# A step's extra matmuls moved between the values and the second half of its score tiles

## The chip, the cores and the metric

The kernel runs on one core of a Trainium2 chip. The metric is the device time of one execution in microseconds (us), the median of several runs. TensorE does the matmuls (PE, and PEld for its weight loads), ScalarE (ACT) the exponentials, VectorE (DVE) the row maxima, GpSimd (POOL) splits of numbers into two parts, and SyncE's queue (SP) the transfers.

## The reference, cut to what matters

Four sequences of 1024 tokens, 256 wide, go through one block: a modulated layer norm, 16-head attention (16 numbers a head), a residual, a second layer norm, and a gated recurrence over the four sequences.

```python
h = _layernorm(x) * (1 + ca) + sa
scores = einsum('bhqd,bhkd->bhqk', Q, K) / sqrt(dk)
probs = softmax(scores)                    # 1024 x 1024 for each of 16 heads, 4 sequences
combined = probs * where(arange(L) == 0, 0.5, 1.0)
x = x + ga * (einsum('bhqk,bhkd->bhqd', combined, V) @ Wo.T + bo)
h = _layernorm(x) * (1 + cb) + sb
for xt in h:                               # over the 4 sequences, c is 1024 x 256
    c = sigmoid(xt@wf.T + c@uf.T + bf) * c + sigmoid(xt@wi.T + c@ui.T + bi) * tanh(xt@wc.T + c@uc.T + bc)
x = x + gb * tanh(h @ wo.T + c @ uo.T + bo)
```

## The kernel before, in words

A **phase** works on the attention of one sequence, in 64 **steps**. A step is one pair of heads and one tile of 128 keys; eight steps make a group (`KT` = 8). The step's own work is:

- four **transposed tiles** (`scoresT<-stack`, line 469, `exponents`): keys by queries, the row maximum already taken off. ScalarE makes the exponentials of each (line 705) into `probs`. The four banks `scoresT0` to `scoresT3` go round in an order called the ring.
- four **score tiles** (`scores<-stack`, line 446, `max_scores`): queries by keys, of a later group (13 steps ahead), used only for the row maximum that VectorE takes of each (line 824). Three banks, `scores0` to `scores2`, are used in turn, so a score tile can be written only when the maximum of the tile three places before it has been read.
- the **values** (`acc<-probs,v_now`, line 488, `weigh_values`): eight matmul instructions that weigh the values with the exponentials of two steps before.

The two tiles of a pair belong to the two heads, which lie on different rows of the array.

Between these the kernel lays the dense work of the neighbouring sequences, one **fill** in most steps (`fill`, planned in `Phase.of_steps`): transposes of normalised or attended tokens (`hT`, `h2T`, `oT`, lines 522 and 549 for `norm`), one small transpose of the split maxima (`maxT`, line 552), projections of six matmuls of 512 columns or twelve of 256 (`qk`, `v`, `wo`, `pre`, and `gate` for the second sequence's phase), and of twelve matmuls of 512 columns (`gate` in the two phases after it). A fill writes a bank of the ring, and an engine must read it out before the ring comes to that bank again: ScalarE for `maxT`, `oT`, `hT`, `h2T`, `qk` and `gate`, VectorE for `norm`, `v`, `wo` and `pre`. In the last 13 steps of the last phase no score tiles are left, and the fills take the score banks instead (`late`). The four phases hold 31, 60, 60 and 33 fills that share the ring.

TensorE runs the instructions in the written order. Before, a step with no fill behind the step ahead of it is: four transposed tiles, two score tiles, values, two score tiles, fill if it has one. A step that follows a fill is: two transposed tiles, two score tiles, values, two transposed tiles, two score tiles, fill. ScalarE and VectorE follow their own written order: `exponentials` and then the fill's `evacuate` on ScalarE, four `maximum` and then `evacuate` on VectorE. Layer-norm work and gate sums of VectorE stand behind these. So the order around the change is written out by hand; only waits on semaphores delay it.

Of the kernel before, what the change touches and what calls it, by code (L numbers as in the profile page):

```python
# [86 lines left out]
def chunk_of(hp):  # L87
    return max(0, hp - 4)
# [7 lines left out]
class Phase:  # L96
# [8 lines left out]
    def __init__(self, b, base, split_base, qkv, post, plan=None):  # L105
        self.b, self.base, self.split_base, self.qkv, self.post = b, base, split_base, qkv, post
        self.by_turns = plan is not None
        self.plan = self.of_steps() if plan is None else plan
        self.order, n = {}, [0, 0]
        for _, name, k in self.plan:  # L110
            self.order[name, k] = tuple(n)
            n[name in BY_ACT] += 1
        self.size = tuple(n)
        self.places = [self.place(n) for n in range(len(self.plan))] if self.by_turns else []

        late = [(name, k) for i, name, k in self.plan if i is not None and not maxima_run(self, i)]
        self.late = late
        self.ring = self.turn_of_banks()
        self.features = [(name, k) for _, name, k in self.plan if name in FEATURES]
        self.at = {step: (name, k) for step, name, k in self.plan}  # L120

    def of_steps(self):
        free = [i for i in range(STEPS) if i % KT not in (2, 4)]
# [26 lines left out]
    def turn_of_banks(self):  # L150

        if self.by_turns:
            return []
        at = {i: (name, k) for i, name, k in self.plan}
        ring = []
        for i in range(STEPS):
            ring += [4 * i + n for n in range(4)]
            if i in at and at[i] not in self.late:
                ring.append(at[i])
        assert all(isinstance(user, int) for user in ring[-TURNS:])  # L160
        return ring

    def in_a_row(self, i):

        return i - 1 not in self.at or self.at[i - 1] in self.late

    def turn(self, user):

# [60 lines left out]
def maxima_run(ph, i):  # L229

    return ph.qkv or i < STEPS - LEAD


def wait_past(eng, sem, value):

    if not isinstance(value, int) or value > 0:
        eng.wait_ge(sem, value)


def adaln_layer(nc, x, w_all, cols_in, rows_in, cT, wmod_in, pieces, x1_spill, pre_spill, out):  # L240
    ctx = ExitStack()
    with ctx:
# [189 lines left out]
        def _(pe):  # L432
# [27 lines left out]
            def exponents(ph, i, n):  # L460

                hp, kt = divmod(i, KT)
                slot = hp % RING
                h, qh = T_ORDER[n]
                if (kt, n) == (0, 0):

                    pe.wait_ge(max_loaded, 32 * (GROUPS * ph.b + hp + 1))

                mm(take_turn(ph, 4 * i + n)[:, :], k_of(slot, h)[0:ROWS, kt * P:(kt + 1) * P],  # L469
                   q_of(slot, h)[0:ROWS, qh * HALF:(qh + 1) * HALF], start=True, stop=True).then_inc(scoresT_full, 1)  # L470

            def weigh_values(ph, i):

                step = STEPS * ph.b + i - LAG
                hp, kt = divmod((i - LAG) % STEPS, KT)

                pe.wait_ge(exp_done, 4 * step + 4)
                if kt == 0:

                    wait_past(pe, acc_used, GROUPS * ph.b + hp)  # L480

                    pe.wait_ge(v_in[chunk_of(hp)], 16 * (ph.b + 1))
                for h in range(2):
                    for qh in range(2):
                        j = 32 * (2 * h + qh)
                        head = 2 * hp + h

                        one = mm(acc[j:j + 32, :], v_now[:, kt, head * VW:head * VW + 32],  # L488
                                 probs[:, step % (LAG + 1), h, qh * HALF:(qh + 1) * HALF],
                                 start=(kt == 0), stop=(kt == KT - 1))  # L490
                one.then_inc(pv_done, 1)
# [138 lines left out]
            def steps(ph, prior):  # L630


                for i in range(STEPS):
                    for n in range(4 if ph.in_a_row(i) else 2):
                        exponents(ph, i, n)
                    if maxima_run(ph, i):
                        for n in (0, 1):
                            max_scores(ph, i, n)
                    if prior or i >= LAG:
                        weigh_values(ph, i)  # L640
                    if not ph.in_a_row(i):
                        for n in (2, 3):
                            exponents(ph, i, n)
                    if maxima_run(ph, i):
                        for n in (2, 3):
                            max_scores(ph, i, n)
                    if i in ph.at:
                        fill(ph, *ph.at[i])

            pe.wait_ge(consts, 1)  # L650
# [11 lines left out]
            for i in range(STEPS - LEAD, STEPS):  # L662
# [3 lines left out]
                if m < len(before.plan) - 1:  # L666
                    _, name, k = before.plan[m]
# [26 lines left out]
        def _(act):  # L694
            run = nc.scalar.activation

            def exponentials(ph, i, tiles):
                step = STEPS * ph.b + i

                wait_past(act, pv_done, step - LAG)  # L700
                for n in tiles:
                    h, qh = T_ORDER[n]
                    m = 4 * i + n
                    act.wait_ge(scoresT_full, 4 * STEPS * ph.b + m + 1)
                    run(probs[:, step % (LAG + 1), h, qh * HALF:(qh + 1) * HALF], scoresT[ph.turn(m)[0]],  # L705
                        ACT.Exp).then_inc(exp_done, 1)

            def evacuate_output(ph, k):
                act.wait_ge(pv_done, STEPS * ph.b + KT * k)
                nc.scalar.copy(o_raw[:, :], acc[:, :]).then_inc(acc_used, 1)  # L710
# [58 lines left out]
            def steps(ph, prior):  # L769
                for i in range(STEPS):  # L770
                    first_tiles = 4 if ph.in_a_row(i) else 2
                    exponentials(ph, i, range(first_tiles))
                    if i % KT == LAG - 1 and (prior or i >= KT):
                        evacuate_output(ph, i // KT)
                    exponentials(ph, i, range(first_tiles, 4))
                    if i in ph.at:
                        evacuate(ph, *ph.at[i])

            act.wait_ge(c_in, 16)
# [35 lines left out]
        def _(dve):  # L815
            v = nc.vector

            def maximum(ph, i, n):
                hp, kt = divmod(i + LEAD, KT)
                m = 4 * i + n  # L820
                h, kh = S_ORDER[n]
                dve.wait_ge(scores_full, 4 * (STEPS * ph.b + LEAD) + m + 1)
                col = (TT * h + kt) * 2 + kh
                v.tensor_reduce(max_half[:, hp % 2, col:col + 1], scores[m % BANKS][:, :], AX.X,  # L824
                                ALU.max).then_inc(scores_used, 1)
# [189 lines left out]
            def steps(ph):  # L1015
                for i in range(STEPS):
                    hp, kt = divmod(i, KT)
                    of_next = ph.qkv or hp < GROUPS - 1
                    if kt == 3 and of_next:
                        split_maxima(ph, hp, 0)  # L1020
                    if maxima_run(ph, i):
                        for n in range(4):
                            maximum(ph, i, n)
                    if i in ph.at:
                        evacuate(ph, *ph.at[i])

                    if ph.qkv and i == 4:
                        dve.wait_ge(xn_in, 16 * (ph.b + 1))
                    if ph.qkv and 4 <= i < 8:
                        norm_stats(0, xn, [2 * (i - 4), 2 * (i - 4) + 1])  # L1030
                    if ph.qkv and i in (8, 9):
                        norm_moments(0, ph.b + 1, i - 8)
                    if ph.qkv and i in NORM1_APPLY:
                        norm_apply(0, ph.b + 1, xn, pair_of_tiles(i, NORM1_APPLY))

                    if ph.post and i in NORM2_STATS:
                        stats_after_attention(ph, NORM2_STATS.index(i))
                    if ph.post and i in NORM2_MOMENTS:
                        norm_moments(1, ph.b - 1, NORM2_MOMENTS.index(i))
                    if ph.post and i in NORM2_APPLY:  # L1040
                        if ph.qkv:
                            dve.wait_ge(act_read, ph.read("hT", 3))
                        norm_apply(1, ph.b - 1, x1, pair_of_tiles(i, NORM2_APPLY))
                    name, k = ph.at.get(i - 1, (None, 0))
                    if name == "gate" and k % 3 == 0:
                        keep_cell(ph, k // 3)
                    if name == "gate" and k % 3 == 2:
                        sum_gates(ph, k // 3)
# [53 lines left out]
            for i in range(STEPS - LEAD, STEPS):  # L1102
# [7 lines left out]
                _, name, k = before.plan[BESIDE_SCORES + min(i - (STEPS - LEAD), 7)]  # L1110
# [433 lines left out]
```

## Time and profile before

| | us |
|---|---|
| median of 3 runs | 1058.58 (1057.39 to 1060.41) |
| the profiled execution, its own time | 1056.78 |
| its span, first to last instruction | 1054.9 |
| TensorE busy | 1002.5 |
| VectorE busy | 828.0 |
| ScalarE busy | 654.4 |
| mean granted TensorE clock, share of full speed | 0.978 |

The span is what the rows below are cut from; the profiled execution's own time is 1.9 us more. Busy time of TensorE counts a matmul from its start to its modelled end, so short waits can lie inside it.

### The profile page before, as it was taken

To read this page: it belongs to the slowest core of one execution; us is meant where nothing else is said; L and a number is where in the kernel's file an instruction comes from. 1 tells how busy PE (TensorE), PEld (TensorE's weight loads), DVE (VectorE), ACT (ScalarE), POOL (GpSimd) and SP (SyncE) were. 2 spreads that over 40 slices of the span, in tenths; PEclk is the share of its full clock that TensorE was granted. 3 is DMA by queue.
4 is the path that set the end of the run, shared out by engine and by line. 5 is a ranking of instruction groups with operands and counts; after the bars stand their busy time and mean duration, and the time that the engine had idled before them with its cause. 6 is when DMAs were issued, how large, how long until landed. Compare 5 with 4: busy or idle time off the path is not lost.

```text
span 1054.9 us, 16565 instructions
## 1 busy us (share of the span) xinstructions
PE 1002.5 (95%) x5840; PEld 501.8 (48%) x5840; DVE 828.0 (78%) x1524; ACT 654.4 (62%) x1231; POOL 297.1 (28%) x414
## 2 busy tenths in 40 slices
PE   5899999999999999999999999999999999999893
PEld 4654344433344444454354454555444335554782
DVE  6588977898899888787898887676788996621578
ACT  3106777677777767767777767555676776556142
POOL 4114443255243432000444413020341112101600
PEclk9967999999999999999999999999999999999997
DMA  6824124121412331121512421021212110001604
GB/s 248 192 79 85 36 70 132 35 77 45 122 32 68 92 116 32 46 69 44 117 31 72 147 76 58 7 71 36 77 32 72 32 32 2 11 32 56 233 1 160
DMA packets 58147, 78.56 MB, mean 74 GB/s; under 512 B 20817, under 2 KB 39121, under 8 KB 57041
## 3 DMA queue, kind: packets, MB, share of 16 engines
q1 hardware_dynamic: 57872, 77.11, 25.1%
q8 instruction: 47, 0.77, 0.3%
q10 hardware_dynamic: 192, 0.39, 0.2%
q14 instruction: 36, 0.29, 0.1%
HBM read 44.97 MB, written 27.26 MB: 68 GB/s over the span
## 4 chain that ended last, share of the span: by engine, by line
PE 86%; DVE 10%; issue 1%; ACT 1%; DMA 1%; SPq 0%; DVEq 0%; ACTq 0%
PE acc L488 23%; PE scoresT L469 18%; PE scores L446 16%; DVE max_half L824 6%; PE scoresT L503 5%; PE scoresT L505 4%; PE scoresT L504 4%; PE scoresT L513 2%; PE scoresT L522 2%; PE scoresT L515 2%; PE scoresT L514 2%; PE scoresT L549 2%; PE scores L503 1%; PE scores L505 1%; PE scores L504 1%
## 5 line engine op out<-in xcount | busy, mean ns | idle before, releaser
L824 DVE TENSOR_REDUCE max_half<-scores 128x1 f32<-128x512 f32 x1024 | 645.5, 684 | 137.9 <-PE scores L446 136.7
L705 ACT ACTIVATE probs<-scoresT 128x512 f32<-128x512 f32 x1024 | 546.0, 600 | 190.1 <-PE scoresT L469 188.8
L446 PE MATMUL scores<-stack 48*128 48x512 f32 x1024 | 287.9, 440 | 15.0 <-DVE max_half L824 12.2
L488 PE MATMUL acc<-probs,v_now 128*32 128x512 f32 x2048 | 273.4, 606 | 0.0
L469 PE MATMUL scoresT<-stack 51*128 51x512 f32 x1024 | 264.4, 479 | 2.3 <-ACT probs L705 1.9
L469 PEld LDWEIGHTS scoresT<-stack 51*128 51x128 f32 x1024 | 107.3, 186 | 219.9 <-ACT probs L705 184.7
L446 PEld LDWEIGHTS scores<-stack 48*128 48x128 f32 x1024 | 138.7, 189 | 122.0 <-DVE max_half L824 109.0
L1287 POOL TENSOR_SCALAR max_parts<-neg_max 128x16 bf16<-128x16 f32 x31 | 6.4, 206 | 283.6 <-DVE neg_max L833 279.2
L488 PEld LDWEIGHTS acc<-probs,v_now 128*32 128x32 f32 x2048 | 40.7, 108 | 78.7 <-issue 47.0
L503 PE MATMUL scoresT<-f_hi,w_hi 128*128 128x512 f32 x134 | 59.6, 445 | 5.1 <-DVE f_lo L892 5.1
L505 PE MATMUL scoresT<-f_hi,w_lo 128*128 128x512 f32 x134 | 53.5, 399 | 0.0
L504 PE MATMUL scoresT<-f_lo,w_hi 128*128 128x512 f32 x134 | 53.4, 398 | 0.0
L766 ACT ACTIVATE gates<-scoresT,cols 128x512 f32<-128x512 f32 x24 | 16.5, 689 | 55.7 <-PE scoresT L505 55.7
L513 PE MATMUL scoresT<-w_hi,f_hi 128*128 128x256 f32 x160 | 48.1, 301 | 0.0
L1175 POOL TENSOR_TENSOR f_lo<-whole,f_hi 128x512 fp32r<-128x512 f32 x36 | 46.1, 1280 | 3.0
L514 PE MATMUL scoresT<-w_lo,f_hi 128*128 128x256 f32 x160 | 44.5, 278 | 0.0
L1164 POOL TENSOR_SCALAR parts<-whole 128x512 fp32r<-128x512 f32 x28 | 17.4, 621 | 96.2 <-ACT whole L747 90.1
L515 PE MATMUL scoresT<-w_hi,f_lo 128*128 128x256 f32 x160 | 44.4, 277 | 0.0
L1173 POOL TENSOR_SCALAR f_hi<-whole 128x512 fp32r<-128x512 f32 x36 | 22.3, 621 | 71.8 <-ACT whole L738 49.5
L747 ACT ACTIVATE whole<-scoresT,cols 128x512 f32<-128x512 f32 x31 | 21.4, 689 | 32.9 <-PE scoresT L505 32.9
L503 PEld LDWEIGHTS scoresT<-f_hi,w_hi 128*128 128x128 f32 x134 | 25.5, 190 | 28.0 <-issue 19.4
L1166 POOL TENSOR_TENSOR parts<-whole,parts 128x512 fp32r<-128x512 f32 x28 | 35.9, 1283 | 2.3
(220 smaller groups left out, 972.8 us busy)
## 6 DMA issues: line engine op xcount, KB each, us to landing
stack<-halves SPq DMA_DIRECT2D x378, 64.0 KB, 2.8
halves<-parts SPq DMA_DIRECT2D x32, 512.0 KB, 2.9
x<-in_x SPq DMA_DIRECT2D x4, 1024.0 KB, 7.7
xn<-in_x SPq DMA_DIRECT2D x3, 1024.0 KB, 5.9
x_spill<-x SPq DMA_DIRECT2D x3, 1024.0 KB, 4.4
pre_spill<-attn SPq DMA_DIRECT2D x12, 256.0 KB, 2.0
stack<-pre_spill SPq DMA_DIRECT2D x3, 1024.0 KB, 7.4
probs<-x_spill SPq DMA_DIRECT2D x12, 256.0 KB, 10.2
```

The source lines that it names most:

```text
L446: mm(scores[m % BANKS][:, :], q_of(slot, h)[0:STACK, kt * P:(kt + 1) * P], k_of(slot, h)[0:STACK, kh * HALF:(kh + 1) * HALF], start=True, ...
L469: mm(take_turn(ph, 4 * i + n)[:, :], k_of(slot, h)[0:ROWS, kt * P:(kt + 1) * P], q_of(slot, h)[0:ROWS, qh * HALF:(qh + 1) * HALF], start=T ...
L488: one = mm(acc[j:j + 32, :], v_now[:, kt, head * VW:head * VW + 32], probs[:, step % (LAG + 1), h, qh * HALF:(qh + 1) * HALF], start=(kt = ...
L503: mm(dst, w1, hi[:, dt, :], start=begin, stop=False)
L504: mm(dst, w1, lo[:, dt, :], start=False, stop=False)
L505: one = mm(dst, w2, hi[:, dt, :], start=False, stop=end)
L513: mm(by_token(dst)[:, c, :], f_hi[:, dt, t], w_hi[:, u, dt, :], start=(dt == 0), stop=False)
L514: mm(by_token(dst)[:, c, :], f_hi[:, dt, t], w_lo[:, u, dt, :], start=False, stop=False)
L515: one = mm(by_token(dst)[:, c, :], f_lo[:, dt, t], w_hi[:, u, dt, :], start=False, stop=(dt == DT - 1))
L705: run(probs[:, step % (LAG + 1), h, qh * HALF:(qh + 1) * HALF], scoresT[ph.turn(m)[0]], ACT.Exp).then_inc(exp_done, 1)
L824: v.tensor_reduce(max_half[:, hp % 2, col:col + 1], scores[m % BANKS][:, :], AX.X, ALU.max).then_inc(scores_used, 1)
L1175: g.tensor_tensor(f_lo[:, dt, half], whole[:, k % 2, :], f_hi[:, dt, half].bitcast(F32), ALU.subtract).then_inc(split_features, 1)
```

## The change: the fill in the middle of its step

In a step whose fill shares the ring, the fill now stands directly behind the values, ahead of the second pair of transposed tiles and the second pair of score tiles. The ring has the fill's turn between the step's second and third transposed tile. ScalarE and VectorE follow: the fill is read out between the first and the second pair of exponentials, or between the first and the second pair of maxima. A step with such a fill, and the step behind one, are written in the split form (two, two, values, two, two). Late fills stay where they were. Every instruction remains, with the same shape; only order and banks change.

```diff
     def turn_of_banks(self):
...
         for i in range(STEPS):
-            ring += [4 * i + n for n in range(4)]
-            if i in at and at[i] not in self.late:
-                ring.append(at[i])
+            ring += [4 * i, 4 * i + 1]
+            if self.shares_ring(i):
+                ring.append(self.at[i])
+            ring += [4 * i + 2, 4 * i + 3]
...
+    def shares_ring(self, i):
+
+        return i in self.at and self.at[i] not in self.late
+
     def in_a_row(self, i):
 
-        return i - 1 not in self.at or self.at[i - 1] in self.late
+        return not self.shares_ring(i) and not self.shares_ring(i - 1)
...
                     if prior or i >= LAG:
                         weigh_values(ph, i)
+                    if ph.shares_ring(i):
+                        fill(ph, *ph.at[i])
                     if not ph.in_a_row(i):
                         for n in (2, 3):
                             exponents(ph, i, n)
                     if maxima_run(ph, i):
                         for n in (2, 3):
                             max_scores(ph, i, n)
-                    if i in ph.at:
+                    if i in ph.at and not ph.shares_ring(i):
                         fill(ph, *ph.at[i])
...
                         evacuate_output(ph, i // KT)
+                    if ph.shares_ring(i):
+                        evacuate(ph, *ph.at[i])
                     exponentials(ph, i, range(first_tiles, 4))
-                    if i in ph.at:
+                    if i in ph.at and not ph.shares_ring(i):
                         evacuate(ph, *ph.at[i])
...
+                    ahead = 2 if ph.shares_ring(i) else 4
                     if maxima_run(ph, i):
-                        for n in range(4):
+                        for n in range(ahead):
                             maximum(ph, i, n)
                     if i in ph.at:
                         evacuate(ph, *ph.at[i])
+                    if maxima_run(ph, i):
+                        for n in range(ahead, 4):
+                            maximum(ph, i, n)
```

TensorE's row in steps 38 and 39 of the second sequence's phase, two transposes of tokens one step apart, before (names carry the bank's number; line 522 is the fill):

```order
L469 MATMUL scoresT2<-stack 128x512
L469 MATMUL scoresT3<-stack 128x512
L446 MATMUL scores1<-stack 128x512
L446 MATMUL scores2<-stack 128x512
L522 MATMUL scoresT0<-ident,xn 128x128 x4
L469 MATMUL scoresT1<-stack 128x512
L469 MATMUL scoresT2<-stack 128x512
L446 MATMUL scores0<-stack 128x512
L446 MATMUL scores1<-stack 128x512
L488 MATMUL acc<-probs,v_now 32x512 x4
L469 MATMUL scoresT3<-stack 128x512
```

The same place of the changed kernel, whose lines are numbered three higher on TensorE:

```order
L491 MATMUL acc<-probs,v_now 32x512 x4
L525 MATMUL scoresT2<-ident,xn 128x128 x4
L472 MATMUL scoresT3<-stack 128x512
L472 MATMUL scoresT0<-stack 128x512
L449 MATMUL scores1<-stack 128x512
L449 MATMUL scores2<-stack 128x512
L472 MATMUL scoresT1<-stack 128x512
L472 MATMUL scoresT2<-stack 128x512
L449 MATMUL scores0<-stack 128x512
L449 MATMUL scores1<-stack 128x512
L491 MATMUL acc<-probs,v_now 32x512 x4
L525 MATMUL scoresT3<-ident,xn 128x128 x4
```

The fill has left the place between two uses of bank `scores1` and now lies between the values and a pair of transposed tiles; the two uses of `scores1` have one pair of transposed tiles and two score tiles between them.

VectorE's row around the `norm` fill of step 10 in the same phase, before:

```order
L824 TENSOR_REDUCE max_half<-scores1 128x1
L824 TENSOR_REDUCE max_half<-scores2 128x1
L824 TENSOR_REDUCE max_half<-scores0 128x1
L824 TENSOR_REDUCE max_half<-scores1 128x1
L930 RECIPROCAL inv_sum<-scoresT0 128x16
L934 TENSOR_TENSOR o_tok<-scoresT0,inv_sum 128x8x16 x2
L833 TENSOR_REDUCE neg_max<-max_half 128x16
L824 TENSOR_REDUCE max_half<-scores2 128x1
```

And now:

```order
L831 TENSOR_REDUCE max_half<-scores1 128x1
L831 TENSOR_REDUCE max_half<-scores2 128x1
L937 RECIPROCAL inv_sum<-scoresT2 128x16
L941 TENSOR_TENSOR o_tok<-scoresT2,inv_sum 128x8x16 x2
L831 TENSOR_REDUCE max_half<-scores0 128x1
L831 TENSOR_REDUCE max_half<-scores1 128x1
L840 TENSOR_REDUCE neg_max<-max_half 128x16
L831 TENSOR_REDUCE max_half<-scores2 128x1
```

The read-out of the fill stands two maxima earlier.

## Rows read from the trace of the kernel before

**Rows 1.** Page, engines: busy us, share of the span, instructions.

```profile
PE 1002.5 (95%) x5840; PEld 501.8 (48%) x5840; DVE 828.0 (78%) x1524; ACT 654.4 (62%) x1231; POOL 297.1 (28%) x414
```

**Rows 2.** Page, costliest groups: busy, mean ns, idle before and releaser.

```profile
L824 DVE TENSOR_REDUCE max_half<-scores 128x1 f32<-128x512 f32 x1024 | 645.5, 684 | 137.9 <-PE scores L446 136.7
```

**Rows 3.** Timeline, TensorE, one step with a transpose fill: start, us, engine, line.

```profile
417.43 1.07 PE L488 MATMUL acc<-probs,v_now 128*32 128x512 f32 x8
...
418.42 0.50 PE L469 MATMUL scoresT<-stack 51*128 51x512 f32 x2
...
418.76 0.40 PE L446 MATMUL scores<-stack 48*128 48x512 f32 x2
...
419.09 0.66 PE L522 MATMUL scoresT<-ident,xn 128*128 128x128 f32 x4
...
419.67 0.50 PE L469 MATMUL scoresT<-stack 51*128 51x512 f32 x2
...
420.01 0.43 PE L446 MATMUL scores<-stack 48*128 48x512 f32 x2
...
420.37 1.06 PE L488 MATMUL acc<-probs,v_now 128*32 128x512 f32 x8
```

**Rows 4.** Timeline around the small fill `maxT`, TensorE, its weight loads and VectorE.

```profile
409.94 0.40 PE L446 MATMUL scores<-stack 48*128 48x512 f32 x2
...
410.38 2.48 DVE L824 TENSOR_REDUCE max_half<-scores 128x1 f32<-128x512 f32 x4 [0.38 <-PE scores L446]
...
410.43 0.90 PE L469 MATMUL scoresT<-stack 51*128 51x512 f32 x2
...
411.12 0.18 PEld L446 LDWEIGHTS scores<-stack 48*128 48x128 f32 x1
...
411.54 1.07 PE L488 MATMUL acc<-probs,v_now 128*32 128x512 f32 x8
```

**Rows 5.** Timeline, TensorE and weight loads, steps without a fill; brackets: idle before, releaser.

```profile
217.96 0.18 PEld L446 LDWEIGHTS scores<-stack 48*128 48x128 f32 x1 [0.51 <-DVE max_half L824]
218.38 1.07 PE L488 MATMUL acc<-probs,v_now 128*32 128x512 f32 x8
...
223.33 0.18 PEld L469 LDWEIGHTS scoresT<-stack 51*128 51x128 f32 x1 [0.40 <-ACT probs L705]
```

**Rows 6.** Timeline, a `gate` fill of six matmuls, from its first to its read-out.

```profile
422.03 0.50 PE L503 MATMUL scoresT<-f_hi,w_hi 128*128 128x512 f32 x1
...
423.61 0.50 PE L469 MATMUL scoresT<-stack 51*128 51x512 f32 x2
423.71 0.69 ACT L766 ACTIVATE gates<-scoresT,first_bias 128x512 f32<-128x512 f32 x1 [0.67 <-PE scoresT L505]
```

**Rows 7.** Windows, values' matmuls alone (eight a step): length, PE, PEld, clock, DMA.

```profile
123.22:204.18 80.96, 24.52 (x184) 3.64 (x184) 1.00 0.27 83
218.38:227.17 8.79, 3.20 (x24) 0.47 (x24) 1.00 0.23 74
287.98:503.82 215.84, 63.97 (x481) 9.50 (x481) 1.00 0.21 62
516.50:748.80 232.30, 63.96 (x480) 9.48 (x480) 1.00 0.20 58
648.87:654.15 5.28, 1.07 (x9) 0.16 (x9) 1.00 0.52 137
761.48:801.04 39.56, 12.80 (x97) 1.90 (x97) 1.00 0.10 25
859.90:925.01 65.11, 17.06 (x128) 2.53 (x128) 1.00 0.02 6
```

**Rows 8.** Timeline and windows near the start, where the granted clock is low.

```profile
86.88 1.93 PE L488 MATMUL acc<-probs,v_now 128*32 128x512 f32 x8
...
85.00:90.00 5.00, 5.00 (x21) 2.49 (x22) 3.33 (x6) 2.41 (x5) 0.00 (x0) 0.51 0.72 75
```

**Rows 9.** Groups by line from 130 to 1000 us: VectorE's layer-norm work.

```profile
L867 DVE TENSOR_SCALAR xn<-xn,mean_var,rstd 128x256 f32<-128x256 f32 x17 | 10.0, 625 | 0.0
```

More of the change, by code:

```diff
@@ L114, in __init__ @@
         self.places = [self.place(n) for n in range(len(self.plan))] if self.by_turns else []
-        late = [(name, k) for i, name, k in self.plan if i is not None and not maxima_run(self, i)]
-        self.late = late
+        self.late = [(name, k) for i, name, k in self.plan if i is not None and not maxima_run(self, i)]
+        self.at = {step: (name, k) for step, name, k in self.plan}
         self.ring = self.turn_of_banks()
         self.features = [(name, k) for _, name, k in self.plan if name in FEATURES]
-        self.at = {step: (name, k) for step, name, k in self.plan}
     def of_steps(self):
@@ L153, in turn_of_banks @@
             return []
-        at = {i: (name, k) for i, name, k in self.plan}
         ring = []
         for i in range(STEPS):
-            ring += [4 * i + n for n in range(4)]
-            if i in at and at[i] not in self.late:
-                ring.append(at[i])
+            ring += [4 * i, 4 * i + 1]
+            if self.shares_ring(i):
+                ring.append(self.at[i])
+            ring += [4 * i + 2, 4 * i + 3]
         assert all(isinstance(user, int) for user in ring[-TURNS:])
         return ring
+    def shares_ring(self, i):
+        return i in self.at and self.at[i] not in self.late
     def in_a_row(self, i):
-        return i - 1 not in self.at or self.at[i - 1] in self.late
+        return not self.shares_ring(i) and not self.shares_ring(i - 1)
     def turn(self, user):
```

## The prediction

> **What bounds the kernel now.** I read the page's engines first: TensorE is busy 95% of the span, VectorE 78% [rows 1]. So whatever TensorE loses inside the steps is lost to the end, unless it was already waiting there. The costliest group is VectorE's maximum of a score tile, 684 ns each [rows 2]; four of them fill most of a short step, so the second question is how TensorE and VectorE pass the three score banks to each other.
>
> Then the timeline of TensorE in a step with a transpose fill [rows 3]. From start to start: values 0.99 us (417.43 to 418.42), pair of transposed tiles 0.34, pair of score tiles 0.33, fill 0.58 (419.09 to 419.67), pair of transposed tiles 0.34, pair of score tiles 0.36 until the next values at 420.37. The sum is 2.94, and nothing in it is a wait: the pieces add up to the step. A fill of six matmuls of 512 columns takes 1.58 (422.03 to 423.61) [rows 6]. A step with twelve such matmuls takes 5.28 [rows 7]; without its other pieces (0.99 + 0.34 + 0.33 + 0.34 + 0.36 = 2.36) its fill is 2.92.
>
> The third view is the place where a fill is so small that the bank decides: `maxT` [rows 4]. The second pair of score tiles starts at 409.94. VectorE takes up its first maximum at 410.38, 0.44 later. At 684 ns it ends about 411.06. At 411.12 TensorE loads the weights of a score tile, the second of the next step, which goes into the same bank, since it is three tiles on. The values follow at 411.54, 0.42 behind it. A plain step shows the same end: a load that had waited 0.51 for a maximum at 217.96, values at 218.38, again 0.42 [rows 5]. So from the start of a second pair of score tiles to the next step's values there is a **chain of 1.60 us** (0.44 + 0.68 + 0.06 + 0.42) that no order of TensorE can shorten: result, maximum, release, next use of the bank, values.
>
> Before the change, TensorE's own work in this stretch is the score pair 0.33, the fill, a transposed pair 0.34 and a score pair 0.36: 1.03 plus the fill. With a transpose that is 1.61, just enough to cover the chain; with a longer fill it covers it amply. The fill is what TensorE does while VectorE takes the maximum that the next step needs.
>
> **The change part by part.** No instruction is added or removed. The fill leaves the stretch between the second score pair and the next step's values and goes into the stretch between the values and the second score pair. In the new stretch no bank is short: the two maxima ahead of it are taken during values and fill. In the old stretch 1.03 of work stays against a chain of 1.60. So each of the 184 steps with a ring fill pays 0.57 of waiting that it did not pay, and the same holds for a step without a fill between two steps with one. The new prices, value start to value start, are 0.99 + fill + 0.34 + 1.60:
>
> - transposes: 3.51 (before, unhindered, 2.94)
> - six matmuls of 512, or twelve of 256, which I take as equal: 4.51 (before 3.94)
> - twelve matmuls of 512: 5.85 (before 5.28)
> - `maxT`: its fill is 410.43 less 409.94, less 0.33 for the score pair, 0.16 [rows 4]; 3.09
> - a step without a fill between two with one: 2.93
>
> The steps of before are not all unhindered, so I set these sums against measured stretches, not against ideal ones [rows 7]:
>
> - second sequence's phase, steps 2 to 61: 20 transposes, 8 `maxT`, 32 six-matmul fills = 70.2 + 24.7 + 144.3 = 239.2, against 215.8: +23.4
> - third, same steps: 12 of the fills are `gate` with twelve matmuls: 255.3 against 232.3: +23.0
> - first phase, steps 14 to 36: 7 transposes, 3 `maxT`, 12 of six, one between: 90.9 against 81.0: +9.9
> - last, steps 2 to 13: 6, 2 and 4: 45.3 against 39.6: +5.7
> - last, steps 34 to 49: 6, 2, 2 and 6 of twelve: 71.4 against 65.1: +6.3
> - an isolated `norm` and `maxT` with a step between: 3.51 + 2.93 + 3.09 = 9.53 against 8.79: +0.74, five places: +3.7. Here the change also gives something back: before, the step between is followed by four transposed tiles in a row, which wait for ScalarE (0.40 in one of them) [rows 5]; now that step is split, and this wait goes. It is in the 9.53. Three single fills near the first phase's start, by the same prices: +0.7.
>
> Together +72.7. These sums already credit the change with all waits that the old stretches held above their unhindered prices, about 17 in the two middle phases (215.8 against 207.5 and 232.3 against 224, by the prices of before).
>
> **VectorE's other work.** It stands behind the second pair of maxima as before, and the long pause of values and fill takes it up, except where it is most: in steps 12 to 15 of three phases two layer-norm instructions of 625 ns are added [rows 9]. Four steps then cost VectorE at least 4 x (2.48 + 1.25) = 14.9 (four maxima 2.48 [rows 4]), against a price of 14.6 in the middle phases and 13.0 in the first. With the read-out of `wo`, which I take at the 0.69 of ScalarE's [rows 6], this adds about 1 in each middle phase and up to 1.9 in the first; I take 3 in all. **The read-out of the fill** starts 0.10 behind the next transposed pair (423.71 against 423.61) and takes 0.69 [rows 6]. The ring hands its bank to the second transposed tile of the next step, which stands 0.34 + 0.33 + 0.11 = 0.78 behind that pair and would then wait until about 0.85. The score tile behind it waits to 0.34 + 1.18 = 1.52 in any case (1.18 is 409.94 to 411.12). So this wait costs nothing, by the cover of the longer one; without that cover it would be about 0.1 a fill, 15 in all. Transfers and GpSimd's splits keep their places by step, and get more time.
>
> So 72.7 + 3 = +76 on the profiled execution's 1056.8, which is 1133. The median of the runs is 1.8 higher than that execution; on it I say **1135**, 7% slower.
>
> The Trainium skill (Perfetto Trace Analysis, Optimization Strategy) says that the same gap repeated on the engine that should be saturated can mean too few buffers in PSUM for the next tile. The trace agrees at `maxT`, where the load at 411.12 stands behind the maximum of the bank [rows 4]; with a fourth score bank the sum by that rule would be near the first rival's.
>
> **The rivals.**
>
> *The banks come free in time (faster).* If the second score tile of the next step found its bank free, the steps would cost only TensorE's work: 0.57 less in each of 192 steps (184 and 8 between), 109 in all, so 73 less 109 = -36 and about 1022, since the old order's waits would be gone too. It needs the chain to be at most 1.03; at 1.22 (36/192 = 0.19 above) the change is even, and below that it is faster. For it: the two maxima of the first pair are then long done. Against it: the 1.60 of `maxT` and the 0.51 of waiting in a plain step [rows 4, 5]. The Trainium skill (Perfetto Trace Analysis, Optimizing Tensor Performance) says that independent matmul groups should rotate through different PSUM banks, so that the read-out of one overlaps the next group; rotating through three is what the score tiles do, and by that rule this rival would hold. The wait in a plain step says that three are not enough here.
>
> *The chain is shorter in a split pair.* In rows 3 the values start 0.36 behind the first tile of the pair, so about 0.25 behind the second. If that held for a tile that waited too, the chain would be 1.43 and the loss 0.17 x 192 = 33 less: about 1102. Against it: two separate places have 0.42.
>
> *No change that can be measured.* The gains (17 and more from waits that vanish, the burst of four tiles) would have to meet the loss at the even point of 1.22; nothing in the rows has that value. About 1058.
>
> *The clock falls.* With new pauses in nearly every step TensorE could be granted the lower of its two levels (1.2 of 2.4 GHz) in places. At a clock of 0.51 the values take 1.93 instead of 1.07 [rows 8]. If a tenth of the 840 us of steps ran so, with a step about 40% longer, it would add some 35: about 1170. Against it: the clock is 1.00 in all the stretches of rows 7, plain steps with their waits among them. The Trainium skill (TensorE: Matmul & The Clock Gate, A second HAM failure mode) describes such a case, matmul groups that cycle through PSUM banks with short idles between and a clock that goes back and forth; no stretch of steps here shows it.
>
> **How the numbers follow.** Forecast 0.82, faster 0.03, no change 0.03, shorter chain 0.08, clock 0.04. About 0.3% is what a measurement of this kernel can tell from no change. The range goes from 1114, some way towards the shorter chain (a chain of 1.49), to 1150, which takes in the unhidden read-outs (+15): slower 0.94, same 0.03, faster 0.03.
>
> **What the changed profile would show.** In a run of transposes, value start to value start near 3.5, with the fill at 0.99 behind the values; a weight load of a score tile that waits about half a microsecond for a maximum just ahead of the values in nearly every step; idle time of TensorE put down to the maximum several times larger; VectorE with a pause of half a microsecond or more ahead of the second pair's maxima. Steps of `maxT` should lose little, those with long fills as much as those with transposes. I am wrong if the values follow the second score pair by about 1.0, or if the granted clock leaves 1.00 in the steps.

## The result, and the profile after

The change makes the kernel slower: 1144.66 us (median of 6 runs, 1140.49 to 1153.63) against 1059.49 for the kernel before (6 runs), a ratio of 1.080 with a 95% interval of 1.0756 to 1.0843. The forecast was 1135, with a range from 1114 to 1150.

The page of the profiled execution, engines and the costliest group, with the columns of [rows 1, 2]; line 831 is the maximum that was line 824:

```profile
span 1142.2 us, 16584 instructions
...
PE 1056.6 (93%) x5840; PEld 529.8 (46%) x5840; DVE 825.6 (72%) x1524; ACT 645.8 (57%) x1231; POOL 295.9 (26%) x414
...
L831 DVE TENSOR_REDUCE max_half<-scores 128x1 f32<-128x512 f32 x1024 | 642.6, 682 | 193.9 <-PE scores L449 193.4
```

VectorE does the same work in the same time and waits 57 us longer for score tiles (193.4 against 136.7 [rows 2]). The chain that ended last, by engine:

```profile
PE 72%; DVE 23%; issue 2%; DMA 2%; ACT 1%; ACTq 0%; SPq 0%; DVEq 0%
```

Before, the same line of the page gave TensorE 86% and VectorE 10%. So VectorE's maxima have come onto the path that sets the end.

One step with a transpose fill, from values to values, TensorE with its weight loads, ScalarE and VectorE (it answers to [rows 3]; brackets are idle time of the engine before the instruction and what ended it; `x4` on VectorE's line joins the two maxima of this step's second pair and the two of the next step's first):

```profile
447.96 1.07 PE L491 MATMUL acc<-probs,v_now 128*32 128x512 f32 x8
...
448.96 0.66 PE L525 MATMUL scoresT<-ident,xn 128*128 128x128 f32 x4
...
449.55 0.50 PE L472 MATMUL scoresT<-stack 51*128 51x512 f32 x2
...
449.65 0.78 ACT L743 ACTIVATE whole<-scoresT,modT 128x512 f32<-128x512 f32 x1 [0.81 <-PE scoresT L525]
449.88 0.40 PE L449 MATMUL scores<-stack 48*128 48x512 f32 x2
...
450.32 2.48 DVE L831 TENSOR_REDUCE max_half<-scores 128x1 f32<-128x512 f32 x4 [1.05 <-PE scores L449]
...
450.49 0.18 PEld L472 LDWEIGHTS scoresT<-stack 51*128 51x128 f32 x1 [0.41 <-ACT whole L743]
...
451.06 0.18 PEld L449 LDWEIGHTS scores<-stack 48*128 48x128 f32 x1 [0.39 <-DVE max_half L831]
...
451.49 0.16 PEld L491 LDWEIGHTS acc<-probs,v_now 128*32 128x32 f32 x8 [0.24 <-ACT probs L710]
```

The step is 3.53 us, 0.59 more than before. The second score pair starts at 449.88; its first maximum starts 0.44 later; the second score tile of the next step is loaded at 451.06, 1.18 behind the pair, and had waited for that maximum; the values follow 0.43 behind it. That is 1.61 from pair to values. VectorE was idle for 1.05 ahead of the four maxima, from 449.27 on: during the fill, the transposed pair and the start of the score pair. The second transposed tile also waits, for the fill's read-out (0.41), but it is loaded at 450.49, and the score tile that decides only at 451.06.

The stretches of [rows 7], value start to value start, now (same columns):

```profile
127.49:219.80 92.31, 24.52 (x185) 3.64 (x185) 1.00 0.23 73
234.01:243.61 9.60, 3.20 (x24) 0.48 (x25) 1.00 0.22 69
306.04:550.00 243.96, 64.83 (x480) 9.52 (x480) 0.99 0.18 55
562.67:821.47 258.80, 63.96 (x480) 9.47 (x480) 1.00 0.18 52
717.49:723.39 5.90, 1.07 (x8) 0.16 (x8) 1.00 0.37 119
834.15:879.65 45.50, 12.79 (x96) 1.90 (x96) 1.00 0.09 22
940.12:1012.14 72.02, 17.06 (x129) 2.53 (x129) 1.00 0.02 7
```

The middle phases' stretches were forecast at 239.2 and 255.3, the others at 90.9, 45.3 and 71.4, the isolated pair at 9.53, the step with twelve matmuls at 5.85. All the steps together took 83.5 us more than before; the forecast had 76.

### The profile page after: what moved, and what is told of

The parts are those of the page before. It is cut to its first block, busy times and chain, and to the rows that moved or that the text cites. A ratio compares the mean times of both kernels' runs of the same rounds, so it can differ in the third digit from the quotient of the medians.

```text
span 1142.2 us, 16584 instructions
## 1 busy us (share of the span) xinstructions
PE 1056.6 (93%) x5840; PEld 529.8 (46%) x5840; DVE 825.6 (72%) x1524; ACT 645.8 (57%) x1231; POOL 295.9 (26%) x414
## 4 chain that ended last, share of the span: by engine, by line
PE 72%; DVE 23%; issue 2%; DMA 2%; ACT 1%; ACTq 0%; SPq 0%; DVEq 0%
PE acc L491 20%; DVE max_half L831 17%; PE scores L449 16%; PE scoresT L472 10%; PE scoresT L506 5%; PE scoresT L508 4%; PE scoresT L507 4%; PE scoresT L516 2%; PE scoresT L525 2%; PE scoresT L518 2%; PE scoresT L517 1%; PE scoresT L552 1%; PE scores L506 1%; PE scores L508 1%; PE scores L507 1%
## 5 line engine op out<-in xcount | busy, mean ns | idle before, releaser
L831 DVE TENSOR_REDUCE max_half<-scores 128x1 f32<-128x512 f32 x1024 | 642.6, 682 | 193.9 <-PE scores L449 193.4
L710 ACT ACTIVATE probs<-scoresT 128x512 f32<-128x512 f32 x1024 | 527.5, 604 | 180.5 <-PE scoresT L472 179.0
L449 PE MATMUL scores<-stack 48*128 48x512 f32 x1024 | 360.9, 458 | 45.8 <-DVE max_half L831 40.1
L472 PE MATMUL scoresT<-stack 51*128 51x512 f32 x1024 | 294.6, 459 | 4.2 <-ACT probs L710 1.9
L449 PEld LDWEIGHTS scores<-stack 48*128 48x128 f32 x1024 | 148.3, 189 | 182.6 <-DVE max_half L831 172.5
L472 PEld LDWEIGHTS scoresT<-stack 51*128 51x128 f32 x1024 | 131.1, 186 | 133.0 <-issue 32.8
L516 PEld LDWEIGHTS scoresT<-w_hi,f_hi 128*128 128x128 f32 x160 | 30.0, 187 | 28.6 <-ACT probs L710 28.5
```

Of the source, the lines that this page charges most:

```text
L449: mm(scores[m % BANKS][:, :], q_of(slot, h)[0:STACK, kt * P:(kt + 1) * P], k_of(slot, h)[0:STACK, kh * HALF:(kh + 1) * HALF], start=True, ...
L516: mm(by_token(dst)[:, c, :], f_hi[:, dt, t], w_hi[:, u, dt, :], start=(dt == 0), stop=False)
```

## The experiments

**Bank theory:** the time is lost where the second score pair is followed directly by the next step, because the second tile there needs the bank of the pair's first tile. **First rival:** the loss comes from what moved along with the fill, its turn in the ring and its read-outs, or from ScalarE getting its second transposed pair late. **Second rival:** the split form costs, since fewer tiles run four in a row.

### TensorE's order alone

On the changed kernel, ring and read-outs as before:

```diff
-            ring += [4 * i, 4 * i + 1]
-            if self.shares_ring(i):
-                ring.append(self.at[i])
-            ring += [4 * i + 2, 4 * i + 3]
+            ring += [4 * i + n for n in range(4)]
+            if self.shares_ring(i):
+                ring.append(self.at[i])
...
-                    if ph.shares_ring(i):
-                        evacuate(ph, *ph.at[i])
                     exponentials(ph, i, range(first_tiles, 4))
-                    if i in ph.at and not ph.shares_ring(i):
+                    if i in ph.at:
                         evacuate(ph, *ph.at[i])
...
-                    ahead = 2 if ph.shares_ring(i) else 4
+                    ahead = 4
```

> Only TensorE's order is that of the changed kernel; the ring has the fill's turn behind the fourth tile as before, ScalarE reads the fill out behind four exponentials and VectorE behind four maxima as before. Bank theory (the second score pair and the next step's second score tile share a bank, 1.60 us from pair to values): a transpose step stays near 3.5 us and the time near the changed kernel's, 1135 to 1150. Rival, the new ring or the new place of the read-outs costs the time: back towards the kernel before, under 1085.

Measured: 1143.66 us (4 runs), 1.0779 of the kernel before (1.0718 to 1.0841), the changed kernel's time. Its timeline in the same place:

```profile
447.46 0.40 PE L448 MATMUL scores<-stack 48*128 48x512 f32 x2
...
447.89 2.48 DVE L828 TENSOR_REDUCE max_half<-scores 128x1 f32<-128x512 f32 x4 [1.05 <-PE scores L448]
...
448.37 0.18 PEld L471 LDWEIGHTS scoresT<-stack 51*128 51x128 f32 x1 [0.71 <-ACT probs L709]
...
449.06 0.16 PEld L490 LDWEIGHTS acc<-probs,v_now 128*32 128x32 f32 x8 [0.24 <-ACT probs L709]
```

The second transposed tile now waits for an exponential and not for a read-out, and for longer (0.71 against 0.41). Yet from pair to values it is again 1.60 (447.46 to 449.06). What the transposed tile waits for is covered by the later wait for the score bank; the first rival's ring and read-outs fall.

### The fill between the second pairs

On the kernel of the first experiment, the fill goes behind the second transposed pair, still ahead of the second score pair:

```diff
-                    if ph.shares_ring(i):
-                        fill(ph, *ph.at[i])
                     if not ph.in_a_row(i):
                         for n in (2, 3):
                             exponents(ph, i, n)
+                    if ph.shares_ring(i):
+                        fill(ph, *ph.at[i])
                     if maxima_run(ph, i):
```

> The fill stands between the second pair of transposed tiles and the second pair of score tiles; ring and read-outs as before the change. Bank theory: the score pair is still followed directly by the next step, so 0.99 + 0.34 + 0.58 + 1.60 = 3.5 us for a transpose step and 1130 to 1150 in all. Rival, what costs is that ScalarE gets its second transposed pair later: the transposed pair is now early, so the time falls back to under 1085.

Measured: 1184.76 us (4 runs), 1.1131 (1.1032 to 1.1229). The direction is the bank theory's and the rival falls: ScalarE has its second pair early, and the time is longer, not shorter. But it is 35 us above the range expected and 41 above the run before it, and the timeline shows why:

```profile
459.01 1.07 PE L490 MATMUL acc<-probs,v_now 128*32 128x512 f32 x8
...
460.01 0.50 PE L471 MATMUL scoresT<-stack 51*128 51x512 f32 x2
...
460.44 0.66 PE L524 MATMUL scoresT<-ident,xn 128*128 128x128 f32 x4
...
461.03 0.50 PE L448 MATMUL scores<-stack 48*128 48x512 f32 x2
...
461.57 2.48 DVE L828 TENSOR_REDUCE max_half<-scores 128x1 f32<-128x512 f32 x4 [1.24 <-PE scores L448]
...
462.32 0.18 PEld L448 LDWEIGHTS scores<-stack 48*128 48x128 f32 x1 [0.75 <-DVE max_half L828]
...
462.74 1.07 PE L490 MATMUL acc<-probs,v_now 128*32 128x512 f32 x8
```

The two tiles of a pair use fewer than half of the array's rows each (51 or 48 of 128 in these lines), values and fill use all of them. A pair that stands alone between values and fill takes 0.43 (460.01 to 460.44), against 0.33 for the same pair with a score pair behind it (449.55 to 449.88 in the changed kernel); and the score pair behind a fill gives its first maximum after 0.54, against 0.44 behind a transposed pair. So the step is 3.73, 0.2 more, and 0.2 times the 184 steps with a fill is 37 us. By the steps of the two profiles it is 36 at full clock, and 8 more where the clock was at its lower level, from 570.6 on for 17 us above all.

### Short maxima, on both kernels

Each maximum is taken over 64 of the 512 columns (the rest of the row maximum is left out), in the changed kernel and in the kernel before:

```diff
-                v.tensor_reduce(max_half[:, hp % 2, col:col + 1], scores[m % BANKS][:, :], AX.X,
+                v.tensor_reduce(max_half[:, hp % 2, col:col + 1], scores[m % BANKS][:, 0:64], AX.X,
```

> The changed kernel with each maximum taken over the first 64 of the 512 columns (the rest of the row maximum is left out): about 0.2 us instead of 0.68. Bank theory: the chain falls from 1.60 to 1.13, and the read-out of the fill is the next wait, 3.0 to 3.1 us for a transpose step; measured against the kernel before with the same short maxima, the loss falls from 85 us to between 10 and 30 (1 to 3%). Rival, the loss does not come from the maxima: against the short kernel before it stays near 85 us (8 to 9%).

> The kernel before with each maximum over 64 columns, as the control for the short changed kernel. Both theories: transpose steps stay at 2.94 us, since TensorE sets them; plain steps fall from 2.70 to about 2.4 and steps with the small fill from 2.94 to about 2.6, so the time falls by 25 to 55 us, to 1005 to 1035.

Measured: 1029.76 (4 runs) and 1005.13 (4 runs), 0.9703 (0.9651 to 0.9756) and 0.9477 (0.9420 to 0.9534) of the kernel before. The difference between the two is 24.6 us in place of 85. The maximum was 220 ns. A transpose step of the changed kernel with short maxima:

```profile
396.39 0.50 PE L472 MATMUL scoresT<-stack 51*128 51x512 f32 x2
...
396.50 0.78 ACT L743 ACTIVATE whole<-scoresT,modT 128x512 f32<-128x512 f32 x1 [0.46 <-PE scoresT L525]
...
396.73 0.40 PE L449 MATMUL scores<-stack 48*128 48x512 f32 x2
...
397.17 0.36 DVE L831 TENSOR_REDUCE max_half<-scores 128x1 f32<-128x64 f32 x2 [2.03 <-PE scores L449]
...
397.33 0.18 PEld L472 LDWEIGHTS scoresT<-stack 51*128 51x128 f32 x1 [0.41 <-ACT whole L743]
...
397.33 0.29 PEld L449 LDWEIGHTS scores<-stack 48*128 48x128 f32 x2
...
397.99 0.16 PEld L491 LDWEIGHTS acc<-probs,v_now 128*32 128x32 f32 x8 [0.37 <-ACT probs L710]
```

The score tiles load right behind the transposed tile at 397.33: no maximum is waited for in such a step any more. What is left is the wait for the fill's read-out, which had been covered. From pair to values it is 1.26, and the step is 3.18 against an expected 3.0 to 3.1; in the kernel before with short maxima it is 2.92. So the maxima carry about 60 of the 85 us, and behind them stands the ring's wait: a step with a transpose is 0.27 longer than in the kernel before with short maxima, one with matmuls 0.18.

### Read-outs behind four maxima, with the new ring

```diff
-                    ahead = 2 if ph.shares_ring(i) else 4
+                    ahead = 4
```

> The changed kernel with VectorE's read-out of a fill behind all four maxima of the step, as before the change, while the ring stays the new one. Bank and ring theory: the next step's second transposed tile waits for the read-out, which now ends about 2.4 us behind the second score pair instead of 0.5, so each of the 63 steps whose fill VectorE reads loses about 1.5 us more: 1144 + 95, 1220 to 1250. Rival, the read-out is covered wherever it stands: within 1% of the changed kernel.

Measured, one run: 1381.5 us. A step with a `norm` fill, TensorE's second transposed tile and the values around it:

```profile
395.47 1.07 PE L491 MATMUL acc<-probs,v_now 128*32 128x512 f32 x8
...
397.84 1.29 DVE L831 TENSOR_REDUCE max_half<-scores 128x1 f32<-128x512 f32 x2 [1.17 <-PE scores L449]
...
399.32 0.49 DVE L941 TENSOR_TENSOR o_tok<-scoresT,inv_sum 128x128 f32<-128x128 f32 x2
...
399.86 0.18 PEld L472 LDWEIGHTS scoresT<-stack 51*128 51x128 f32 x1 [2.27 <-DVE o_tok L941]
...
400.52 1.40 PE L491 MATMUL acc<-probs,v_now 128*32 128x512 f32 x8
```

This step is 5.05 us, 1.5 more than the changed kernel's, as expected. But the whole is far outside the 1220 to 1250 expected; the granted clock is the other part:

```profile
571.09:575.63 4.54, 4.37 (x24) 2.07 (x23) 3.78 (x7) 2.56 (x6) 0.00 (x0) 1.00 0.02 4
590.67:596.62 5.95, 4.19 (x29) 2.38 (x28) 3.78 (x7) 2.76 (x6) 1.05 (x1) 1.00 0.29 74
100.00:300.00 200.00, 179.45 (x864) 77.02 (x862) 126.24 (x230) 106.92 (x206) 61.77 (x87) 0.82 0.17 50
300.00:560.00 260.00, 224.96 (x1150) 100.31 (x1150) 167.24 (x314) 137.50 (x262) 69.61 (x97) 0.86 0.19 55
```

The first two rows are one step each at full clock (the column behind the five engines): a fill of six matmuls that ScalarE reads takes 4.54, as in the changed kernel, and one of twelve short matmuls that VectorE reads 5.95 in place of 4.51. From 100 to 1290 us the clock stood at 0.82 to 0.88 in five successive stretches of 200 to 290 us (two are shown); some steps without any fill took 4.16 instead of 2.70. Here the rival of the prediction that the clock falls is to be seen, in a kernel whose waits are longer.

The steps of this profile tell the two parts from each other. Up to the last fill of the ring they are 234 us longer than the changed kernel's. The 117 steps that ran wholly at full clock and whose fill ScalarE reads, or that have none, add nothing (0.0 us together). The 22 at full clock whose fill VectorE reads add 1.4 each, which would be some 90 us for all 63. So, by this estimate, some 145 us are the clock; 91 of them lie in 60 steps that have no read-out of VectorE at all. Of the 53 falls of the clock between 121 and 1251 us, 51 begin in a step whose fill VectorE reads or within 1.1 us behind one, and two at the turn of a phase. It is one execution, and that the waits bring the falls is argued from this order, not shown by a run of its own.

### The split form alone

On the kernel before:

```diff
     def in_a_row(self, i):
 
-        return i - 1 not in self.at or self.at[i - 1] in self.late
+        return not self.shares_ring(i) and not self.shares_ring(i - 1)
```

> The kernel before with only the split form of the changed kernel: a step with a fill, and the step behind it, are written two, two, values, two, two, but the fill stays at the step's end, with ring and read-outs as before. Bank theory: the fill still covers the chain, so nothing of the loss appears: 8 steps between two fills fall from 3.39 to 2.94 (-3.6 us), some 16 isolated fills rise from 2.70 to 2.94 (+4): 1055 to 1064, within 0.5%. Rival, the split form is what costs, as pairs no longer run four in a row: over 1080.

Measured: 1068.78 us (10 runs, 1062.14 to 1071.7), 1.0068 (1.0036 to 1.0101). That is 8 us more than the kernel before, outside what I expected, and a tenth of the change's loss. By the steps of the profile at full clock the split form itself gives +1.9 us: isolated fills rise from 2.70 to 2.94, the steps between fall only to 3.17 (the loads of score tiles wait for VectorE's maxima there). The profiled execution has the rest in the clock:

```profile
505.00:512.00 7.00, 5.96 (x36) 2.02 (x34) 6.10 (x10) 5.27 (x11) 2.06 (x3) 1.00 0.74 237
512.00:535.00 23.00, 22.78 (x89) 8.30 (x89) 13.46 (x25) 11.22 (x23) 10.77 (x12) 0.55 0.30 60
```

Its timeline there, TensorE alone:

```profile
508.77 1.06 PE L492 MATMUL acc<-probs,v_now 128*32 128x512 f32 x8
...
512.22 0.51 PE L450 MATMUL scores<-stack 48*128 48x512 f32 x2 [0.82 <-DVE max_half L828]
...
520.66 1.94 PE L492 MATMUL acc<-probs,v_now 128*32 128x512 f32 x8
```

At the turn to the third phase the clock stood at 0.55 for 23 us, about its lower level: values that take 1.06 just ahead of it took 1.94. The fall comes behind a wait of 0.82 for a maximum. But that wait alone does not bring it, as the kernel before has the same wait in the same place, and its clock is 1.00 from 500 to 520 us there:

```profile
510.65 0.50 PE L446 MATMUL scores<-stack 48*128 48x512 f32 x2 [0.82 <-DVE max_half L824]
```

The clock is in the median too. The mean granted clock of a run is 0.966 in the median of the ten runs and 0.974 in that of the 18 of the kernel before; eight of the ten, and four of the 18, lie at 0.968 or below; and the two of the ten at 0.974 and 0.975 took 1062.14 and 1062.83, inside the range expected. Why the falls are more frequent with the split form stays open. The second rival does not explain the change's 85 us.

### VectorE's other work later

If whatever stands ahead of a maximum lengthens the chain, work can be taken out of it. On the kernel before, the reduction in a group's fourth step goes behind the four maxima, and gate sums wait for a step with a long fill:

```diff
-                    if kt == 3 and of_next:
-                        split_maxima(ph, hp, 0)
                     if maxima_run(ph, i):
                         for n in range(4):
                             maximum(ph, i, n)
+                    if kt == 3 and of_next:
+                        split_maxima(ph, hp, 0)
...
-                    name, k = ph.at.get(i - 1, (None, 0))
-                    if name == "gate" and k % 3 == 0:
-                        keep_cell(ph, k // 3)
-                    if name == "gate" and k % 3 == 2:
-                        sum_gates(ph, k // 3)
+                    short = ("norm", "maxT")
+                    for j in (i - 2, i - 1):
+                        late = ph.at.get(j + 1, (None, 0))[0] in short
+                        name, k = ph.at.get(j, (None, 0))
+                        if name != "gate" or late != (j == i - 2):
+                            continue
+                        if k % 3 == 0:
+                            keep_cell(ph, k // 3)
+                        if k % 3 == 2:
+                            sum_gates(ph, k // 3)
```

> The kernel before with two pieces of VectorE's work moved out of the stretch between a maximum and the next: the reduction of the maxima in the fourth step of a group goes behind the step's four maxima instead of ahead, and gate sums that stood behind a step with a short fill (norm or maxT) go one step later, behind a step with a long one. Bank theory (whatever stands ahead of a maximum lengthens the chain to the next values): the steps behind norm fall from 4.24 towards 4.05, those of 4.78 and 6.15 to 3.95 and 5.3, together 5 to 10 us, a ratio of 0.990 to 0.996. Rival, these waits are covered by others: no change.

Measured: 1058.09 us (12 runs), 0.9972 (0.9945 to 0.9998) of the kernel before. In the profile the gate steps fell as expected, from 4.78 to 3.92 and from 6.15 to 5.28; the steps behind `norm` only from 4.24 to 4.14. The ratio lies outside the 0.990 to 0.996 expected and is hardly told from no change, although the steps at full clock are 5.9 us shorter in the profile; the mean granted clock of the runs is lower here too, 0.970 in the median against 0.975.

### A version ahead of both

On that kernel, the sum behind the sixth gate is made in two halves, one step apart, and a fill two steps behind another one gets the split form:

```diff
-        return i - 1 not in self.at or self.at[i - 1] in self.late
+        return not (self.shares_ring(i - 1) or self.shares_ring(i) and self.shares_ring(i - 2))
...
                         if k % 3 == 2:
-                            sum_gates(ph, k // 3)
+                            sum_gates(ph, k // 3, 0 if k == 5 else None)
+                    if ph.at.get(i - 2) == ("gate", 5):
+                        sum_gates(ph, 1, 1)
```

> The kernel before with three edits that the prices of the steps suggest: VectorE's reduction and gate sums later, as in the run before; the sum behind the sixth gate in two halves over two steps (4.77 to about 4.0, three times: -2.3 us); and the split form for a fill that follows a fill two steps back (about -1.5 us). Together with the -3.7 us of the steps of that run: -7 to -8 us against the kernel before, a ratio of 0.990 to 0.996. Rival, the gate sums only move their wait to a neighbour: a ratio of 0.997 or more.

Measured: 1050.16 us (7 runs), 0.9913 (0.9876 to 0.9950), inside the range expected: 9 to 11 us ahead of the kernel before, by the ratio or by the medians, and 94 ahead of the changed one. In the profile the steps are 9 us shorter. The first gate step of the third phase that had taken 6.15:

```profile
668.96:674.24 5.28, 5.28 (x30) 2.93 (x29) 3.89 (x7) 2.48 (x5) 0.00 (x0) 1.00 0.02 5
```

5.28 is the unhindered price; the step behind the sixth gate fell from 4.77 to 4.06.

## Why the prediction was right, and where it missed

**The chain and its price held.** From the second score pair to the next values the prediction gave 1.60, made of 0.44, 0.68, 0.06 and 0.42; the changed kernel shows 1.61, with the waits at the places named. The short maxima show that it is the maxima: 60 of 85 us go with them. TensorE's order alone is enough for the whole loss. That the wait is for the bank is read from the rows and from the order of the uses; no run gives the score tiles a fourth bank.

**The sum was 7.5 us short in the steps.** Mean time of a step by its fill, from the value starts of both traces:

| fill | steps | before | price forecast | after |
|---|---|---|---|---|
| transposes | 65 | 3.02 | 3.51 | 3.60 |
| six matmuls, or twelve of 256 | 70 | 4.07 | 4.51 | 4.56 |
| twelve matmuls | 18 | 5.46 | 5.85 | 5.90 |
| `maxT` | 30 | 2.88 | 3.09 | 3.11 |
| none, between two fills | 8 | 3.39 | 2.93 | 2.96 |

The largest part is that the usual step is 0.02 to 0.05 over its price (3.53, 4.53, 5.90, 3.11), 4 to 5 us in all: a sum of pieces that was slightly low. The term that the reasoning had wrong is the read-outs of VectorE, which I had put at nothing because of the bank's cover. That fails where gate sums stand ahead of them. In the last `norm` step of each of the two middle phases TensorE waits for the read-out itself:

```profile
533.25 1.28 DVE L831 TENSOR_REDUCE max_half<-scores 128x1 f32<-128x512 f32 x2
...
533.48 0.50 PE L472 MATMUL scoresT<-stack 51*128 51x512 f32 x2
...
534.73 0.49 DVE L941 TENSOR_TENSOR o_tok<-scoresT,inv_sum 128x128 f32<-128x128 f32 x2
...
535.27 0.18 PEld L472 LDWEIGHTS scoresT<-stack 51*128 51x128 f32 x1 [0.99 <-DVE o_tok L941]
```

The maxima of the first pair come only after the gate sums, the read-out behind them ends 1.7 us behind the second transposed pair in place of the 0.8 I used, and the steps take 4.60 and 4.41. That is 2 us in two steps. The layer-norm work cost about 2.5 us against the 3 put down for it. One fall of the clock, named below, is another 1.3.

**Another 3.8 us lie ahead of the steps.** The first values start at 90.68 instead of 86.88, in a part that the change leaves as it was: the first score tile waits there for a transfer and starts at 42.74 instead of 41.0, and the clock is at its lower level for 3.4 us from 44.5 on. In the other traces with full maxima the first values start between 85.9 and 89.9, a spread as wide as this difference, so it is probably scatter, though 90.68 lies just outside.

**The rivals.** The banks do not come free in time; the chain is not shorter in a split pair (0.43 from the waiting tile's load to the values, not 0.25). The clock stayed at full speed in the steps but for one place, where it fell for 3.4 us behind the wait for the read-out just shown: the values took 1.94 at 536.50 and the step was 1.3 us longer. A clock that leaves 1.00 was one of the prediction's signs of being wrong, and the 35 us of that rival did not come. Behind it stood the Trainium skill (TensorE: Matmul & The Clock Gate, A second HAM failure mode), with groups of matmuls that cycle through banks, short idles between them, and a clock that goes back and forth; of the runs here, the kernel with the read-outs behind four maxima looks like that for most of its time. The Trainium skill (Perfetto Trace Analysis, Optimizing Tensor Performance) says that independent groups should rotate through banks so that the read-out of one overlaps the next group's matmuls. The score tiles rotate through three: with a maximum of 0.68 us the load at 451.06 still waits in this order, with one of 0.22 us no score tile of such a step waits for a maximum.

## What to carry to other kernels

When two uses of a buffer have a fixed delay between them, look for what TensorE does in that stretch: it is cover, and moving it to a place where nothing is waited for costs its length, up to what the delay then lacks in cover. Price such a move as a chain (result, read, release, next use) against the work left between the two uses, and check the order of VectorE's other work for what stands ahead of the read. The same reading finds gains: work that stands ahead of the read can go to a step whose cover is long.

## What the runs showed of the hardware

A pair of matmuls that use fewer than half of the array's rows each (51 or 48 of 128) takes 0.43 us when it stands alone between matmuls over all rows (460.01 to 460.44). Two such pairs in a row between them take 0.34 + 0.33 [rows 3], not twice 0.43, and a pair behind a full-row matmul gives its first result 0.10 later than one behind another pair (0.54 against 0.44). Two pairs in a row are therefore about 0.2 us cheaper than the same pairs apart, which made the fill between the pairs worse than the fill ahead of them.

The clock was full in the steps of the changed kernel but for one place, though each of its transpose steps is 0.59 longer by waits, and stood at 0.82 to 0.88 for most of the kernel whose read-outs come behind four maxima, where the second transposed tile waits 2.27 us: by the five means some three tenths of that time were spent at the lower of the two levels (1.2 of 2.4 GHz). It cost some 145 us, by the estimate above, where the prediction's rival had given a falling clock 35. The same wait of 0.82 at the turn of a phase went with a fall in one trace and without one in another.
